# Second cross-attention rebuilt: scores made in both orientations, 50-row stacked products, values held stationary

**Profile.** How to read it: one execution, slowest core, us unless ns; L and a number is a source line. 1 busy time by engine, 2 the same in 40 slices (tenths; PEclk the granted TensorE clock), 3 DMA queues, 4 the chain that set the end, 5 groups by cost and what they waited for, 6 DMA issues and landing times.

```text
span 532.0 us, 14032 instructions
## 1 busy us (share of the span) xinstructions
PE 444.0 (83%) x5006; PEld 359.8 (68%) x5006; DVE 431.6 (81%) x992; ACT 307.7 (58%) x770; POOL 296.7 (56%) x478
## 2 busy tenths in 40 slices
PE   4988887946999999999999858898888882877694
PEld 3877776833999999999999744776777661322242
DVE  1788886467699889998999644899999987999893
ACT  2666676516244553345436335999999996355660
POOL 6355578522476766776666278588888841000054
PEclk9999998557899999999999985999999995799978
DMA  8555662322111232212321189000000000000012
GB/s 264 208 199 192 202 205 82 100 48 67 32 61 61 70 115 64 64 59 60 117 66 53 58 184 160 17 20 20 20 20 20 10 2 0 1 0 0 2 57 101
DMA packets 31157, 41.02 MB, mean 77 GB/s; under 512 B 5552, under 2 KB 26320, under 8 KB 31120
## 3 DMA queue, kind: packets, MB, share of 16 engines
q1 hardware_dynamic: 23168, 26.83, 15.4%
q0 software_dynamic: 6912, 13.41, 10.3%
q10 hardware_dynamic: 1040, 0.35, 0.3%
HBM read 31.26 MB, written 9.32 MB: 76 GB/s over the span
## 4 chain that ended last, share of the span: by engine, by line
PE 38%; DVE 23%; ACT 14%; issue 11%; DMA 7%; POOL 3%; DVEq 1%; SPq 1%; ACTq 0%; POOLq 0%
PE ps L790 18%; PE ps L801 7%; ACT region_w L1127 6%; DMA region_r<-in_ctxT 3%; ACT region_w L1136 3%; DVE nm L1515 2%; DVE region_w L1619 2%; DVE region_w L1301 2%; DVE region_w L1641 2%; PE ps L743 2%; PE ps L706 1%; PE ps L735 1%; DVE region_w L1522 1%; DMA xs<-in_x 1%; PE ps L779 1%
## 5 line engine op out<-in xcount | busy, mean ns | idle before, releaser
L790 PE MATMUL ps<-region_r,region_x 128*128 128x128 f16 x1872 | 112.5, 221 | 3.5 <-DVE region_x L1429 1.9
L790 PEld LDWEIGHTS ps<-region_r,region_x 128*128 128x128 f16 x1872 | 109.1, 98 | 5.4 <-issue 2.7
L1127 ACT ACTIVATE region_w<-ps,nm 128x128 f32<-128x128 f32 x256 | 77.1, 434 | 6.9 <-DVE nm L1515 6.9
L557 POOL DMA_INDIRECT planes<-region_r,dest_i x39 | 48.7, 1250 | 42.0 <-DVE region_r L1422 42.0
L1065 ACT ACTIVATE region_r<-ps 128x512 f32<-128x512 f32 x39 | 23.3, 597 | 76.1 <-PE ps L790 76.1
L801 PE MATMUL ps<-region_r 128*128 128x256 f16 x468 | 57.5, 273 | 1.9 <-DVE region_r L1416 1.9
L550 POOL DMA_INDIRECT xg_row<-rows_kept,source_i x39 | 39.8, 1021 | 33.2 <-DVE source_i L1388 17.2
L1522 DVE TENSOR_TENSOR region_w<-ps,region_w 128x512 f16<-128x512 f32 x64 | 43.9, 686 | 7.4 <-ACT region_w L1136 5.1
L801 PEld LDWEIGHTS ps<-region_r 128*128 128x128 f16 x468 | 44.1, 98 | 6.6 <-DVE region_r L1435 2.1
L1515 DVE TENSOR_REDUCE nm<-ps 128x4 f32<-128x512 f32 x64 | 43.5, 681 | 3.9 <-PE ps L872 3.9
L1136 ACT CAST region_w<-ps 128x512 f16<-128x512 f32 x64 | 42.6, 665 | 3.3 <-PE ps L882 3.3
(11 more groups left out here) (254 smaller groups left out, 1048.0 us busy)
## 6 DMA issues: line engine op xcount, KB each, us to landing
region_x<-in_experts SPq DMA_DIRECT2D x10, 768.0 KB, 4.4
stage<-in_experts SPq DMA_DIRECT2D x6, 768.0 KB, 4.2
xs<-in_x SPq DMA_DIRECT2D x4, 512.0 KB, 8.7
region_r<-in_ctxT SPq DMA_DIRECT2D x16, 128.0 KB, 4.3
rows_kept<-region_x SPq DMA_DIRECT2D x16, 128.0 KB, 2.2
region_w<-in_ctxT SPq DMA_DIRECT2D x16, 128.0 KB, 2.1
out_x<-region_r SPq DMA_DIRECT2D x16, 128.0 KB, 1.7
xs<-planes POOLq DMA_DIRECT2D x2, 768.0 KB, 10.3
```

The costliest lines, as they stand in the source:

```text
L557: pool.indirect_dma_start(out=planes[:, :], in_=y_out[:, n % 2, :], in_offset=None, out_offset=bass.IndirectOffsetOnAxis(ap=dest_i[:, n:n ...
L790: last = mm(bank(1 + 2 * k.p + n // HC)[:, n % HC * P:(n % HC + 1) * P], w[:, c, n * P:(n + 1) * P], xgT[:, k.p, (a + c) * P:(a + c + 1) * P],
L1127: last = act.activation(pr1[:, s % 2, j * P:(j + 1) * P], bank(4 + s)[:, j * P:(j + 1) * P], ACT.Exp, bias=nm1[:, s, j:j + 1])
```

**Old kernel.**

- median of three runs: 534.86 us (534.27 to 541.08)
- the profiled execution's own time: 533.71 us
- its span in the trace: 532.0 us
- busy over the span: PE / DVE / ACT / POOL: 83% / 81% / 58% / 56%
- busy in 390 to 410 us: PE / DVE / ACT / POOL, of 20 us: 18.06 / 19.36 / 19.07 / 17.11 us
- granted TensorE clock in 350 to 430 us: 1.00
- granted TensorE clock in 330 to 350 us: 0.88

**Task.**

```python
x = x + _L0_xattn_ref(_layernorm(x), ctx_1024, ctx_1024, ...)   # one head of 256, causal
x = x + _L0_ffn_ref(_layernorm(x), ...)                         # 8 experts, the 2 best of each token
x = x + _L1_xattn_ref(ctx_1024, _layernorm(x), ctx_1024, L1_xattn_Wk, L1_xattn_Wq, L1_xattn_Wv)
x = x + _L1_ffn_ref(_layernorm(x), ...)                         # fake-quantised gated product

def _L1_xattn_ref(k, q, v, Wk, Wq, Wv):
    # 16 heads of 16
    kh, qh, vh = [jnp.einsum('bshd,ed->bshe', a, W) for a, W in ((kh, Wk), (qh, Wq), (vh, Wv))]
    scores = jnp.einsum('bqhd,bkhd->bhqk', qh, kh) / np.sqrt(D_HEAD)
    attn = jax.nn.softmax(scores, axis=-1)
    return jnp.einsum('bhqk,bkhd->bqhd', attn, vh).reshape(b, s, D_EMBED)
```

**Patch.** The scores are made twice from rows stacked per head, once with queries as rows (for the maximum) and once with keys as rows. A stack has 48 rows (high, high, low of the queries against high, low, high of the keys), and for the second product two more, which hold the negative maximum and a constant, so the subtraction happens in the product. The stacks are filled by transfers from SBUF to SBUF. Exponentials act on the second, turned scores, 512 columns at a time without a bias, and their result goes straight into the product with the values, in fp32, with 32 columns of values stationary in one quarter of the array. That output is copied, turned back on TensorE, and divided. The turning and splitting of exponentials, the masked keys, and the split of the values are gone, the last also from the first attention. All engines' lists of steps are new, with larger leads; and the products that TensorE did only to keep running in this stage are gone.

```diff
-        vch, vcl = take([2, NH, DH + 1], f16), take([2, NH, DH + 1], f16)
-        pr1 = take([2, 4 * P])
-        pTh, pTl = take([2, 4 * P], f16), take([2, 4 * P], f16)
+        qhl = [take([2, DC, P], f16) for _ in range(2)]
+        kst = [take([NH, P], f16) for _ in range(4)]
+        qst = [take([NH, P], f16) for _ in range(4)]
+        nmh = [take([2, NH], f16) for _ in range(2)]
+        mT = [take([P], f16) for _ in range(2)]
+        pT = take([2, GROUP * P])
+        oT = take([2, GROUP * P])
         o1 = take([2, NH, DH])
-        nm1 = sb("nm1", [P, 4, 4])
+        one_rows = take([P], f16)
...
@@ -421,9 +427,32 @@
 
 
             def load_keys(k):
-                at_least(sp, c_k, k.t - 1)
+                at_least(sp, c_kl, k.t - 1)
                 sp.dma_start(k1s[:, k.p, :, :],
-                             ctxT[k.t, :, :].rearrange("(c p) s -> p c s", p=P)).then_inc(c_kin[k.p], 16)
+                             keysT[k.t, :, :].rearrange("p (c s) -> p c s", c=DC)).then_inc(c_kin[k.p], 16)
+
+            def stack(rows, part):
+                return rows[part * DH:(part + 1) * DH, :, :]
+
+            def keys_stacked(k):
+                at_least(sp, c_st, (k.t - 3) * GROUP)
+                sp.wait_ge(c_kh, k.t + 1)
+                for part in (0, 2):
+                    sp.dma_start(stack(kst[k.t % 4], part), khl[k.p][:, 0, :, :]).then_inc(c_kst[k.p], 16)
+                sp.wait_ge(c_kl, k.t + 1)
+                sp.dma_start(stack(kst[k.t % 4], 1), khl[k.p][:, 1, :, :]).then_inc(c_kst[k.p], 16)
+
+            def queries_stacked(k):
+                at_least(sp, c_st, (k.t - 3) * GROUP)
+                sp.wait_ge(c_qc, k.t + 1)
+                for part in (0, 1):
+                    sp.dma_start(stack(qst[k.t % 4], part), qhl[k.p][:, 0, :, :]).then_inc(c_qst[k.p], 16)
+                sp.wait_ge(c_ql, k.t + 1)
+                sp.dma_start(stack(qst[k.t % 4], 2), qhl[k.p][:, 1, :, :]).then_inc(c_qst[k.p], 16)
+
+            def maxima_stacked(k):
+                sp.wait_ge(c_mc, k.t + 1)
+                sp.dma_start(qst[k.t % 4][3 * DH:3 * DH + 2, :, :], mT[k.p][0:2 * NH, :]).then_inc(c_mst[k.p], 16)
 
             sp.wait_ge(m_w3, NT)
             for t in range(2):
@@ -437,9 +466,15 @@
                     sp.dma_start(y_in[:, a:b, j, :],
                                  planes[(j * T + a) * P:(j * T + b) * P, :].rearrange("(t p) d -> p t d", p=P)
                                  ).then_inc(back_in[n][j], 16)
-            with sp.Fori(1, T // 2) as i:
-                for p in range(2):
-                    load_keys(Tile(2 * i + p, p, i))
+            sp.wait_ge(const_ready, 3)
+            for t in range(4):
+                sp.dma_start(kst[t][3 * DH:3 * DH + 2, :, :], one_rows[0:2 * NH, :]).then_inc(c_kst[t % 2], 16)
+
+            def later_loads(k):
+                if k.t > 1:
+                    load_keys(k)
+
+            steps(sp, T, [(2, maxima_stacked), (6, keys_stacked), (8, later_loads), (5, queries_stacked)], peel=T)
 
...
             def keys(k):
                 pool.wait_ge(c_kin[k.p], (k.half + 1) * 16)
-                if isinstance(k.t, int) and k.t < 2:
-                    pool.wait_ge(m_w3, NT)
-                else:
-                    pool.wait_ge(c_s, (k.t - 1) * 4)
+                if k.half > 0:
+                    pool.wait_ge(c_kst[k.p], kst_from[k.p] + k.half * 48)
                 nc.gpsimd.tensor_tensor(khl[k.p][:, 0, :, :], k1s[:, k.p, :, :],
                                         ones[:, :].unsqueeze(1).to_broadcast([P, DC, P]),
                                         ALU.mult).then_inc(c_kh, 1)
                 pool.wait_ge(c_kh, k.t + 1)
                 nc.gpsimd.tensor_tensor(khl[k.p][:, 1, :, :], k1s[:, k.p, :, :], khl[k.p][:, 0, :, :],
                                         ALU.subtract).then_inc(c_kl, 1)
-                pool.wait_ge(c_kl, k.t + 1)
-                for n, to in enumerate((kh, kl)):
-                    for par in range(2):
-                        ins = nc.gpsimd.tensor_tensor(
-                            to[:, k.p, :, par, :], khl[k.p][:, n, :, :],
-                            parity[:, par:par + 1].unsqueeze(2).to_broadcast([P, DC, P]), ALU.mult)
-                ins.then_inc(c_k, 1)
-
-
-            def values(k):
-                if isinstance(k.t, int) and k.t < 2:
-                    pool.wait_ge(m_w3, NT)
-                else:
-                    pool.wait_ge(c_v, (k.t - 1) * 4)
-                nc.gpsimd.tensor_copy(vch[:, k.p, :, :], v1h[:, k.t, :, :])
-                nc.gpsimd.tensor_copy(vcl[:, k.p, :, :], v1l[:, k.t, :, :]).then_inc(c_vv, 1)
...
-            steps(pool, T, [(2, values), (0, add), (4, c_power), (3, later_keys)], peel=T)
+            steps(pool, T, [(6, c_power), (6, later_keys), (0, add)], peel=T)
...
-                    last = nc.tensor.transpose(bank(1 - k.p)[:, c * P:(c + 1) * P],
+                    last = nc.tensor.transpose(bank(0)[:, c * P:(c + 1) * P],
                                                xn[:, 0, c * P:(c + 1) * P], ident[:, :])
                 last.then_inc(c_tr, 1)
 
             def c_project(k):
                 pe.wait_ge(c_trc, k.t + 1)
-                mm(bank(1 - k.p)[:, 0:D], bdqs[:, :], xT[:, 0, 0:D], start=True,
-                   stop=True).then_inc(c_q, 1)
-
-            def c_scores(pair):
+                mm(bank(0)[:, 0:D], bdqs[:, :], xT[:, 0, 0:D], start=True, stop=True).then_inc(c_q, 1)
+
+            def c_scores(g):
                 def step(k):
-                    if pair == 0:
-                        pe.wait_ge(c_ql, k.t + 1)
-                        pe.wait_ge(c_k, k.t + 1)
-                    for c in range(DC):
-                        terms = ((qh, kh), (qh, kl), (ql, kh))
-                        for m, (a, b) in enumerate(terms):
-                            for s in (2 * pair, 2 * pair + 1):
-                                strip = slice(32 * s, 32 * s + 32)
-                                last = mm(bank(4 + s)[:, 2 * c * P:(2 * c + 2) * P], a[k.p][strip, c, :],
-                                          b[strip, k.p, c, :, :].rearrange("p a s -> p (a s)"),
-                                          start=(m == 0), stop=(m == len(terms) - 1))
-                    last.then_inc(c_s, 2)
+                    if g == 0:
+                        pe.wait_ge(c_qst[k.p], qst_from[k.p] + (k.half + 1) * 48)
+                        pe.wait_ge(c_kst[k.p], kst_from[k.p] + (k.half + 1) * 48)
+                    at_least(pe, c_sm, k.t * GROUP + g - 1)
+                    for j in range(GROUP):
+                        n = g * GROUP + j
+                        last = mm(bank(4 + g % 2)[:, j * P:(j + 1) * P], qst[k.t % 4][0:3 * DH, n, :],
+                                  kst[k.t % 4][0:3 * DH, n, :], start=True, stop=True)
+                    last.then_inc(c_s, 1)
                 return step
 
-            def c_ptrans(s):
+            def c_maxima_turned(k):
+                pe.wait_ge(c_m, k.t + 1)
+                at_least(pe, c_mc, k.t)
+                nc.tensor.transpose(bank(1).bitcast(f16)[0:2 * NH, 0:P],
+                                    nmh[k.p].rearrange("p n h -> p (n h)"), ident_h[:, :]).then_inc(c_mt, 1)
+
+            def c_scores_turned(g):
                 def step(k):
-                    pe.wait_ge(c_e, k.t * 4 + (s + 1))
-                    for j in range(4):
-                        last = nc.tensor.transpose(bank(2 + s % 2)[:, j * P:(j + 1) * P],
-                                                   pr1[:, s % 2, j * P:(j + 1) * P], ident[:, :])
-                    last.then_inc(c_t, 1)
+                    if g == 0:
+                        pe.wait_ge(c_mst[k.p], mst_from[k.p] + (k.half + 1) * 16)
+                    at_least(pe, c_e, k.t * GROUP + g - 1)
+                    for j in range(GROUP):
+                        n = g * GROUP + j
+                        last = mm(bank(6 + g % 2)[:, j * P:(j + 1) * P], kst[k.t % 4][0:3 * DH + 2, n, :],
+                                  qst[k.t % 4][0:3 * DH + 2, n, :], start=True, stop=True)
+                    last.then_inc(c_st, 1)
                 return step
 
-            def c_values(s):
+            def c_values(g):
                 def step(k):
-                    if s > 0:
-                        idle_products(1, bank(k.p)[:, NH * (DH + 1):BLK], gate_row[:, 0:BLK - NH * (DH + 1)])
-                    pe.wait_ge(c_tl, k.t * 4 + (s + 1))
-                    if s == 0:
-
-                        pe.wait_ge(c_ql, min(T, k.t + 2) if isinstance(k.t, int) else k.t + 2)
-                        pe.wait_ge(c_vv, k.t + 1)
-                    for c in range(DC):
-                        for par in range(2):
-                            h = c * NBD + 2 * s + par
-                            at = (2 * c + par) * P
-                            terms = ((pTh, vch), (pTh, vcl), (pTl, vch))
-                            for m, (a, v) in enumerate(terms):
```

(193 more changed lines are left out.)

9 lines of the change are left out of this document (4 added, 5 removed).

**Outcome.** Slower: a run takes 16.7% more time than it did.

The changed kernel takes 626.35 us (median of four runs, 625.46 to 627.07) against 535.7 us before (median of four runs, 534.27 to 541.08): 1.167 times as long, 95% interval 1.162 to 1.172. Its profiled execution has a span of 624.0 us, 92.0 more than before.

A forecast was written before the change was run, and what follows sets the result against it. VectorE bounded the second attention before; TensorE was to become the limit, or nearly so. 534.9 - 20 (tiles) + 8 (fill) - 1 (first attention) = 522 us, with better overlap in the fill 520 us likeliest, range 508 to 535 us.

The forecast's parts named there:

- VectorE loses 2.7 us of work a tile: Second attention: subtractions of low halves go, maxima stay, a 0.4 us split is added; about 5.0 us a tile left.
- TensorE has 5.4 us of work a tile: Second attention: scores 1.9, values 1.6, turning and projecting about 1.9 us; 5.9 us a tile with waits, saving 20 us.
- The other side: Second attention: seven more stacking transfers a tile come too late, turns last about 8 us, 556 us; slower by over 2%: 0.13.
- The fill costs 8 us more: Second attention's start: two transfers and twice-made scores precede the first tile's exponentials, and leads are longer; 8 us added.
- The first attention gains 1 us: First attention: VectorE loses 16 subtractions, but the stage waits largely for loads; 1 us saved.

**Why the prediction was wrong.**

I forecast 520 us, a gain, from a shorter turn of the second attention's loop; measured were 626 us. The main cause is the order of transfers in the sync engine's queue: the transfers that stack the keys wait there for a buffer that comes free one turn too late, and the row maxima, which the next tile needs first, stand behind them. With six buffers instead of four for the stacks, and nothing else changed, the kernel took 567 us; with four buffers and the keys stacked five tiles ahead instead of six, 567 us too. So 59 of the 91 us came back when that wait was taken away. What six buffers leave of the loss is for the most part TensorE's clock, at 1.2 GHz through the whole stage: eight products a tile that nothing reads brought it to 2.4 GHz, and the time fell to 544 us.

- **VectorE loses 2.7 us of work a tile, is left with 5.0 us and is no longer the limit.** The size was about right: two tiles of 14.0 us hold 10.44 us of its work, 5.2 us a tile. That it is no longer the limit holds for the measured kernel. At the upper clock, where a tile took 5.40 us, VectorE was busy 19.42 us of 20 (360 to 380 us), nearly a limit beside TensorE's 19.58.

- **TensorE has 5.4 us of work a tile, and a tile takes 5.9 us with waits.** The work was right; the 0.5 us for waits and the price of the clock were wrong. In each turn of the changed kernel's steady state TensorE waited about 5 us for the row maxima's transfer (5.05 us in the one shown). With the clock at 2.4 GHz and the queue mended (six buffers, and products that nothing reads ahead of the first three tiles only; 543.5 us in all), a tile took 5.40 us until the clock fell, and its turn without the wait was 5.4 us where such products kept TensorE busy through the queue's wait (606.5 us). But I took the price of the score products from a stretch that ran mostly at the upper level (0.94 to 1.00 from 130 to 300 us) and that of the value products from one at 0.66 (310 to 315 us), and did not ask which level this stage would keep. At 1.2 GHz the same tile took 8.87 us, longer than the 7.18 of the kernel before. The dropped products that only kept TensorE running were not enough to explain it: without them the kernel before kept its clock for the most part (1.00 in three of the five stretches from 340 to 440 us, 0.91 and 0.83 in the others) and took 535.3 us.

- **The other side: transfers come too late and a turn lasts 8 us, 556 us.** The right place, but far too small: I put 0.8 us a tile on it, and a tile took 6.8 us more (14.0 against 7.18), of which 5.1 went with six buffers. I counted the extra transfers as latency on a path. They cost as an order: a turn is the 7.5 us from a tile's first turned score until its last is done, plus the 6.5 us in which the queue, freed by that last one, issues seven transfers of 0.6 us each and then the maxima's, until that has landed, 14.0 us together. The lead of six tiles and the four buffers were in the diff, and 6 - 4 = 2 says which tile must be finished (the keys of tile k+6 wait for the turned scores of tile k+2); I didn't put that number beside the step at which the maxima are wanted.

- **The two losses are separate: each stays when the other is taken away.** The wait left TensorE busy about 13 of 20 us (13.57 in 400 to 420 us), at the lower level. With products that nothing reads in the gap the clock was 1.00 and a tile took 10.8 us instead of 14.0, and the queue's wait stayed (78.2 us in all). With the wait taken away the clock stayed at 0.50 though TensorE showed as busy 20.00 us of 20; eight such products a tile brought it back to 1.00, and 567 us became 544. The Trainium skill, page "TensorE: Matmul & The Clock Gate", section "HAM oscillation — how this bites in real kernels", tells of products that start at the lower level after each wait for a transfer; the changed kernel's trace agrees as to the level, with 0.50 in every stretch from 320 to 540 us, but with six buffers these waits were gone and the level was the same. The Trainium skill, Part 1 of the same page, section "What's actually happening", says that activity releases the throttle; that a TensorE shown as busy throughout stayed at 0.50 for 100 us (360 to 460 us with six buffers) does not fit it as it stands, and the measurement decides. The record of busy time is partly modelled, which may be the reason; no run here shows it.

- **The fill costs 8 us more.** Too little: the first finished tile came 18.8 us later (357.8 against 339.0 us), and still 15.6 later (354.6) with six buffers and added products at the start, where the clock was at 0.92 in 330 to 340 us and at 1.00 from there. These products lie in part on the fill's longest chain themselves, so that is no clean measure of it. In the changed kernel the first score products wait 7 us for the first stacks, whose transfers run beside those that gather the expert layer's rows; no run takes the fill apart.

- **The first attention gains 1 us.** It gains more, but little of it arrives: the expert layer's first product starts at 129.83 us instead of 133.01, the second attention's first normalisation at 317.72 instead of 318.04.

What stays open: at the upper level a tile took 5.40 us, 1.78 less than before, and 15 tiles of that would be worth 27 us by my estimate, against the first tile's 16 us of delay; no run held the level to the end without added work, so that sum was not measured. What went ahead of the loss of the level near 390 us, in the kernel that had reached it, was seen (waits for transfers, TensorE busy 4.29 of 5 us); that they were its reason was not shown.

**What to carry to other kernels.**

A queue that issues transfers in order is an engine like the others: write down for each wait in it which tile's which step releases it, and look whether something needed sooner stands behind; the number of tiles ahead minus the number of buffers gives the tile. Price a rewritten TensorE stage at both clock levels, and ask whether its waits will let it keep the upper one; a mean taken elsewhere holds only at the clock of that place. When the work shrinks and the time grows, the row of the queue's own waits is the first to read.

**What was not expected of the hardware.**

- An issue of a 64 KB transfer from SBUF to SBUF held the sync engine's queue for 0.60 us; the eight issues of a tile sum to 4.84 us, so a turn of 5.40 us leaves the queue little room. The Trainium skill, page "Perfetto Trace Analysis", section "What "DMA-bound" means", names an issuing queue full of slices as a bound of its own; at 5.40 us a tile it comes near that here, with 4.84 us of issues.
- More work made an engine that was shown as full faster: with eight added products a tile, which took 1.41 us each turn, the clock rose from 0.50 to 1.00 and the turn fell from 8.87 to 6.81 us.
